# Splitting the fourth weight in the prologue: ScalarE takes Wo's high part, GpSimd its low part

## What was changed

Wo's high part moves from GpSimd to ScalarE, behind Wr's high part. Its low part moves from VectorE, where it stood behind the statistics of other0, to GpSimd, where it takes the place of the high part, chunk by chunk, and counts on a semaphore of its own. The two consumers that waited for VectorE's count of 16 chunks now wait for GpSimd's count of 4: the first output product, and ScalarE before it writes into the buffer that held the raw Wo.

```diff
+        pool_w = sem("pool_w_lo")
...
             def attn_out(b, ph, t):
...
-                pe.wait_ge(dve_w, 4 * CH)
+                pe.wait_ge(pool_w, CH)
...
                     if "other" in kind:
 
-                        act.wait_ge(dve_w, 4 * CH)
+                        act.wait_ge(pool_w, CH)
                         act.wait_ge(s_plain[ch], 16 * (2 * b + int(kind[-1])))
...
             weight_hi("r")
+            weight_hi("o")
 
             act.wait_ge(dve_w, 3 * CH)
...
             tile_stats(0, "A", "other0", False)
-            weight_lo("o")
             with dve.Fori(0, HALF - 1) as b:
...
-            pool.wait_ge(s_w[3], 16)
             for ch in range(CH):
-                G.tensor_copy(WH["o"][:, ch, :], RAW["o"][:, ch, :]).then_inc(hi_w["o"], 1)
+                pool.wait_ge(hi_w["o"], ch + 1)
+                G.tensor_tensor(WL["o"][:, ch, :], RAW["o"][:, ch, :], WH["o"][:, ch, :].bitcast(F32),
+                                ALU.subtract).then_inc(pool_w, 1)
```

## The program it belongs to

```python
def attn(x, time_decay, time_first, time_mix, Wk, Wv, Wr, Wo):      # x is already normalised
    xs = jnp.pad(x, ((0, 0), (1, 0), (0, 0)))[:, :T]                # the token before
    xm = x * time_mix + xs * (1.0 - time_mix)
    k = jnp.exp(jnp.minimum(xm @ Wk.T, 60.0)); v = xm @ Wv.T; r = xm @ Wr.T
    ...                                                             # Wm: decay by lag, per head
    wkv = jnp.einsum('htu,buhd->bthd', Wm, heads(k * v))
    sum_k = jnp.einsum('htu,buhd->bthd', Wm, heads(k)) + 1e-16
    return (jax.nn.sigmoid(r) * wkv / sum_k) @ Wo.T

def ffn(x, weight, gamma_ln, beta_ln):
    xn = layernorm(x, eps=1e-3) * gamma_ln + beta_ln
    beta = jnp.mean(jnp.abs(weight)); w_q = clip(round(weight / (beta + 1e-5)), -1, 1)
    gamma = jnp.max(jnp.abs(xn))                                    # over the whole batch
    return (clip(xn * 128 / gamma, -128 + 1e-5, 128 - 1e-5) @ w_q) * (gamma * beta / 128)

xn = layernorm(x)                                                   # x: 8 x 1024 x 512, fp32
return x + attn(xn, ...) + ffn(xn, ...)
```

## The kernel as it stood

| what | value |
| --- | --- |
| median of 3 runs | 900.13 us |
| the profiled execution, its own time | 901.96 us |
| its span in the profile | 900.2 us |
| mean granted TensorE clock | 0.992 |
| TensorE busy | 875.6 us (97%) |
| VectorE busy | 766.1 us (85%) |
| ScalarE busy | 510.4 us (57%) |
| GpSimd busy | 213.7 us (24%) |

### Its profile

The page is one execution under the profiler, slowest core; times in us unless marked ns, Lnnn a source line. Parts: engine busy times, 40 slices in busy tenths (PEclk is TensorE's granted clock), DMA queues, the critical chain, the costliest instruction groups (busy, mean ns, idle before and its releaser), DMA issues.

```text
span 900.2 us, 12791 instructions
## 1 busy us (share of the span) xinstructions
PE 875.6 (97%) x3984; PEld 716.1 (80%) x3984; DVE 766.1 (85%) x1278; ACT 510.4 (57%) x834; POOL 213.7 (24%) x242
## 2 busy tenths in 40 slices
PE   2989999999999999999999999999999999999998
PEld 2778888788878888788888888888888888888886
DVE  5998898989898999989897897878978888789684
ACT  4584767657584767667554554544646536355441
POOL 5543316143352326150030120110201103012000
PEclk9899999999999999999999999999999999999999
DMA  8221515042422415045542345223441443424311
GB/s 280 105 84 70 164 47 184 16 152 71 151 82 84 150 54 179 12 163 164 179 149 94 105 152 187 94 104 140 151 154 67 164 140 96 138 105 141 94 48 47
DMA packets 59841, 107.13 MB, mean 119 GB/s; under 512 B 7712, under 2 KB 7712, under 8 KB 59808
## 3 DMA queue, kind: packets, MB, share of 16 engines
q1 hardware_dynamic: 59808, 106.73, 35.1%
HBM read 64.76 MB, written 41.96 MB: 119 GB/s over the span
## 4 chain that ended last, share of the span: by engine, by line
PE 85%; DVE 8%; issue 3%; ACT 2%; POOL 1%; DMA 1%; SPq 0%; DVEq 0%; ACTq 0%; POOLq 0%
PE kvr L508 16%; PE kvr L510 16%; PE kvr L509 16%; PE out_banks L529 7%; PE out_banks L526 7%; PE out_banks L528 7%; PE out_banks L547 6%; PE out_banks L549 6%; PE transposed L461 2%; DVE bn_stats L833 1%; PE out_banks L461 1%; DVE scans L967 1%; DVE xm_lo L913 1%; DVE absmax L896 1%; DMA x<-in_x 1%
## 5 line engine op out<-in xcount | busy, mean ns | idle before, releaser
L1236 POOL TENSOR_TENSOR evacuated<-normed,mix_over_ffn_row 128x512 f32<-128x512 f32 x28 | 51.2, 1830 | 339.1 <-DVE ffn_lo L913 339.1
L508 PE MATMUL kvr<-xm_hi,wk_hi 128*128 128x512 f32 x256 | 104.1, 406 | 3.9 <-DVE xm_lo L913 3.9
L508 PE MATMUL kvr<-xm_hi,wv_hi 128*128 128x512 f32 x256 | 103.6, 405 | 1.6 <-DVE wv_lo L918 1.3
L508 PE MATMUL kvr<-xm_hi,wr_hi 128*128 128x512 f32 x256 | 103.6, 405 | 0.0
L526 PE MATMUL out_banks<-wo_hi,rwkv_hi 128*128 128x512 f32 x256 | 101.5, 397 | 0.0
L529 PE MATMUL out_banks<-wo_hi,rwkv_lo 128*128 128x512 f32 x256 | 101.3, 396 | 0.0
L528 PE MATMUL out_banks<-wo_lo,rwkv_hi 128*128 128x512 f32 x256 | 101.2, 395 | 0.0
L510 PE MATMUL kvr<-xm_hi,wk_lo 128*128 128x512 f32 x256 | 100.9, 394 | 0.0
L510 PE MATMUL kvr<-xm_hi,wr_lo 128*128 128x512 f32 x256 | 100.6, 393 | 0.0
L510 PE MATMUL kvr<-xm_hi,wv_lo 128*128 128x512 f32 x256 | 100.6, 393 | 0.0
L509 PE MATMUL kvr<-xm_lo,wk_hi 128*128 128x512 f32 x256 | 100.4, 392 | 0.0
(11 more groups left out here) (136 smaller groups left out, 1936.5 us busy)
## 6 DMA issues: line engine op xcount, KB each, us to landing
other<-ffn_input SPq DMA_DIRECT2D x64, 256.0 KB, 5.4
x<-in_x SPq DMA_DIRECT2D x15, 1024.0 KB, 5.8
other<-in_x SPq DMA_DIRECT2D x8, 1024.0 KB, 5.9
ffn_input<-evacuated SPq DMA_DIRECT2D x32, 256.0 KB, 4.9
ffn_input<-parked SPq DMA_DIRECT2D x32, 256.0 KB, 2.1
attn_scratch<-x SPq DMA_DIRECT2D x8, 1024.0 KB, 4.4
parked<-attn_scratch SPq DMA_DIRECT2D x8, 1024.0 KB, 7.3
out<-parked SPq DMA_DIRECT2D x8, 1024.0 KB, 5.2
```

What stands on the lines that cost most here:

```text
L508: nc.tensor.matmul(KVR[:, m, :], hi, XH[t][:, ch, :], start=(ch == 0), stop=False)
```

## Timing with the edit

Run time stayed within half a per cent, down by 0.21%.

The changed kernel takes 898.24 us (median of 22 runs, 897.35 to 899.62), the kernel before 900.01 us (22 runs beside it, 899.11 to 901.53). The ratio is 0.9979, with a 95% interval of 0.9973 to 0.9985: 1.8 us faster. Where two profiles are compared in what follows, times are therefore counted from the start of those first transposes.

What follows compares the result with a forecast made beforehand. TensorE, busy for 97% of the span, was taken to set the pace from the second wait on; of VectorE's 2.5 to 4 us, 1.5 to 2.3 reach own1's statistics: 900.1 - 1.9 = 898.2 us, range 896.8 to 899.7.

Steps and rivals of the forecast that it cites:

- The first wait: TensorE before the first v product: Wv's low part ends 1.7 us earlier, so the 1.3 us wait goes.
- The second wait: TensorE's 2.2 us wait for the normalised tile, ending near 54 us: own1's statistics gain 1.5 to 2.3 us, carried to the end.
- what VectorE gets back: Wr's low part, now beside GpSimd's subtractions: VectorE may give 1 to 1.7 us back.
- GpSimd's lateness: GpSimd subtracts Wo at 1.83 us a chunk until 33.4 us, so other0 comes up to 0.7 us late.
- the 2.46 us off VectorE: VectorE ahead of own1's statistics: it loses Wo's low part, 2.46 us, counted within its 2.5 to 4 us.
- the limit set for what reaches own1: Own1's statistics on VectorE: of VectorE's 2.5 to 4 us only 1.5 to 2.3 us reach them.
- The way to a slower kernel: GpSimd's subtractions slow VectorE and push other0 3 us back, own1 follows late: 901 us; chance of slower 0.06.
- The clock: TensorE at half clock between 21 and 30 us: a missing pause may restore it sooner, mostly meeting the second wait earlier.

Runs made afterwards that it cites:

- the pause put back: The change with TensorE's v products also waiting for the second chunk of Wr's low part, nothing altered on other engines; 898.83 us, ratio 0.9991.

## Looking back

### Why the prediction was right, and the steps of it that were not

**The main cause.** The kernel is 1.8 us faster (898.24 against 900.01 us, ratio 0.9979, 0.9973 to 0.9985) because GpSimd no longer copies Wo while VectorE subtracts Wv. With Wo's high part moved to ScalarE and nothing else changed, VectorE keeping the low part, the kernel took 897.84 us (ratio 0.9978, 0.9969 to 0.9987): the whole gain. Moving the low part off VectorE adds nothing that can be measured. That GpSimd itself has more time is not the cause: before, it was done with the copies 6.05 us before it could go on to other0, the next tile, for whose statistics from VectorE it waited.

**The first wait, as predicted.** The forecast was that Wv's low part would fall from 4.14 to 2.46 us once the copies were gone, and with it TensorE's first wait, 1.29 us before the first product of v. It took 2.49 us, and the wait is gone. The traces show 1.04 us a chunk of Wv beside the copies (4.14 / 4) and 0.62 us alone (2.49 / 4). "SBUF — State Buffer" of the Trainium skill, section "SBUF: two separate sides", says that a VectorE operation on two SBUF inputs and a GpSimd operation that reads SBUF contend for one pair of ports, and that whichever starts first holds it for the whole instruction. The traces agree where GpSimd copies: the copies and the subtractions took turns, one for one. They bear it out less plainly where GpSimd subtracts, as the last section shows.

**The second wait, as predicted.** TensorE waits a second time, for 2.1 us, at slot 8, which transposes the normalised tile own1. The forecast was that VectorE's statistics of own1 would start 1.5 to 2.3 us earlier, and that TensorE would carry this to the end. They start 2.32 us earlier, the second wait ends 2.31 us earlier, and from its end to the end of the span TensorE needed 846.1 us before (900.2 - 54.08) and 845.6 us after (895.6 - 50.01). Up to 0.52 us of the 2.32 us can be the clock's, which was at half for longer in the profile of before: that is how long VectorE waited for TensorE's slot 4 there. The medians of the runs, where the kernel before mostly had full clock (14 of 23 runs at 1.000), give 1.8 us. The two sides of the cause both count there. With the copies only held back until Wv was done, so that TensorE started on v early but VectorE lost 1.24 us on Wr instead (3.73 against 2.49 us), the kernel took 899.07 us. With VectorE free but TensorE held back before v, it took 899.06 us by the median, with an interval that reaches the kernel before, and in part at a lower clock. Own1's statistics stand in VectorE's order behind its work on slot 4, the first transposes of other0, and slot 4 comes through TensorE, so an early start of one engine without the other is worth about half by the medians.

**A step that was wrong: what VectorE gets back.** The prediction charged 1 to 1.7 us for Wr's low part running beside GpSimd's subtractions. Wr's part took 2.49 us after and 2.48 us before: nothing. It was GpSimd that waited: its first subtraction took 2.96 us from 24.47 us on, the other three 3.77 us together, 1.26 us each. VectorE was already in a row of subtractions when GpSimd's first one was issued, and kept its pace through the row.

**A step mis-sized: GpSimd's lateness.** The prediction had GpSimd at 1.83 us a chunk and up to 0.7 us late for other0. It took 6.69 / 4 = 1.67 us a chunk, the wait in it, and came to other0 0.16 us later than before, counted from the first transposes. Yet the subtraction is not free, and the prediction measured its lateness against the wrong time. Before, GpSimd had waited for VectorE, which is now earlier; with the low part left on VectorE it came to other0 1.65 us sooner than in the change (17.80 against 19.45 us). With the subtraction left out the kernel took 897.15 us, 1.1 us less by the medians and 0.4 us less among runs at the same mean clock of 0.996, and own1's statistics started 0.8 us earlier.

**A step that counted too much: the 2.46 us off VectorE.** The prediction named them as part of what is won. The run with the low part left on VectorE shows that they are not: the subtraction costs the path to own1 about as much on GpSimd as it did on VectorE. On GpSimd it makes ScalarE wait 1.87 us for other0 and TensorE then 0.31 us at slot 4, and VectorE waits 0.47 us for slot 4 ahead of own1's statistics (28.45 us after the first transposes); left on VectorE there is no such wait, and VectorE's own work sets them (28.68 us). VectorE was rid of 4.1 us in all (2.46 + 1.65), and 2.3 us reached own1. That the sum came out near the measured time rests on the limit set for what reaches own1, 1.5 to 2.3 us, and not on this term. No row was given for that limit, so in the size there was luck as well.

**The way to a slower kernel** that the prediction named, GpSimd's work slowing VectorE and pushing other0 and own1 back, did not come with this change, but it exists. With both parts of Wo on GpSimd, its copies running into its subtractions, Wr's low part took 6.14 us and the kernel 903.07 us (ratio 1.0036, 1.0022 to 1.0050).

**The clock.** It was left open and did not make the result. Of 23 runs of the kernel before, 14 at a mean granted clock of 1.000 have a median of 899.62 us and 4 at 0.992 one of 900.72 us; the changed kernel's one run at 1.000 took 897.85 us, 1.8 us under the former. The other 21 had 0.994 to 0.998, less than most runs of the kernel before, and were faster all the same. In the profiles the stretch at half clock before v ended sooner than before, as the prediction thought possible, but it is missing altogether in two kernels that put a pause of 0.73 and 1.74 us before v, so the missing pause is not shown to be the reason. How the clock falls behind each wait, and whether the change makes either level rarer, stays open.

### What to carry to other kernels

When GpSimd and VectorE split work in a prologue, look for the rows of VectorE's two-input operations that take clearly longer than their twins of the same shape (1.04 against 0.62 us here), and move GpSimd's work away from beside them, to ScalarE if it has a gap. Count what is freed at the next place where engines meet: here the statistics behind slot 4 needed both VectorE and TensorE early. A gain of 2 us at the start survives 850 us of a kernel whose TensorE hardly waits again (1.2 us before and 1.7 us after, behind the second wait).

### What the runs showed of the hardware

Who pays for an overlap is not settled by who comes first, nor shared evenly. I had expected one cost for the overlap, whichever engine is first. In the change, GpSimd's first subtraction was issued while VectorE was in an unbroken row of two-input operations: VectorE's four took 2.49 us, as alone, and GpSimd's first took 2.96 us, until 1.2 us after the end of that row; its other three took 1.26 us each. With the pause put back it was the same (2.49 us, and 2.60 us for GpSimd's first). GpSimd's own timeline of the change:

```profile
24.47 2.96 POOL L1180 TENSOR_TENSOR wo_lo<-parked,wo_hi 128x512 fp32r<-128x512 f32 x1 [3.57 <-ACT wo_hi L685]
...
27.38 3.77 POOL L1180 TENSOR_TENSOR wo_lo<-parked,wo_hi 128x512 fp32r<-128x512 f32 x3
```

A copy on GpSimd got in where this subtraction did not. With the copies held back until Wv was done, GpSimd's first copy was also issued inside an unbroken row of VectorE, 0.22 us after the start of Wr's first chunk (24.40 and 24.18 us); yet the two took turns from there, and VectorE lost 1.24 us (3.73 against 2.49 us).

With both parts of Wo on GpSimd, its subtractions followed its copies without a gap, while it was taking turns with VectorE: the two went on alternating, and the four operations took 6.14 us on VectorE and 6.77 us on GpSimd. So a subtraction of GpSimd waited for the whole row in one case and for single operations in the other. Whether the kind of its first operation decides this, or the moment at which it is issued, is read from no run made for it and stays open.
